# First layer and second norm of a Macaron block in two halves of the tokens, and a later load of the relative value table

## The diff under test

x comes in two transfers with a semaphore each, and the first norm's moments and roots go by halves. TensorE takes the first half of the tokens through up and down projection between the two halves of the first norm's transposes, then the second half; the second half's warming matmuls are four instead of three, and the first half's seven are gone. VectorE normalises the first half for the second norm ahead of the second half's residual, and does `left_queries` ahead of the second half's normalise. W1 and b1 are loaded by ScalarE's queue. `tv` is loaded after block 1's queries are loaded, not ahead of their stores.

```diff
-WARM_NORM, WARM_SPLIT, WARM_END = (7, 3), 8, 4
+WARM_NORM, WARM_SPLIT, WARM_END = 4, 8, 4
...
-            sp.dma_start(x_in, x_t).then_inc(x_loaded, 16)
-            for loads, loaded in ((cst_loads, cst_loaded), (up_loads, up_loaded), (relk_loads, relk_loaded), (down_loads, down_loaded),
+            for hf in range(2):
+                sp.dma_start(x_in[:, 2 * hf:2 * hf + 2, :], x_t[:, 2 * hf:2 * hf + 2, :]).then_inc(x_loaded[hf], 16)
+            for loads, loaded in ((cst_loads, cst_loaded), (relk_loads, relk_loaded), (down_loads, down_loaded),
...
-            sp.wait_ge(ext_made, 48)
-            sp.dma_start(tv[:], bass.AP(relv_ext.tensor, 0, [[HD, P], [1, TVW * HD]])).then_inc(tv_loaded, 16)
...
                 if n == 0:
                     sp.wait_ge(q_stored, N_STORED)
                     load_queries(sp, 1)
+                    sp.wait_ge(ext_made, 48)
+                    sp.dma_start(tv[:], bass.AP(relv_ext.tensor, 0, [[HD, P], [1, TVW * HD]])).then_inc(tv_loaded, 16)
...
+            transpose_half(0, 0)
+            pe.wait_ge(up_loaded, 16 * len(up_loads))
+            first_up(0)
+            transpose_half(0, 1)
+            pe.wait_ge(down_loaded, 16 * len(down_loads))
+            first_down(0)
+            first_up(1)
+            first_down(1)
+
             pe.wait_ge(qkv_loaded, 16 * len(qkv_loads))
-            for hf in range(2):
-                warm(WARM_NORM[hf], ps_x[:, S * hf:S * hf + S])
-                transpose_half(1, hf)
...
+            transpose_half(1, 0)
+            pe.wait_ge(xnT_made, 3)
+            pe.matmul(ps_s[:, S:S + HALF_S], wq_sb[:], xnT[1][:, 0:HALF_S], start=True, stop=True).then_inc(q_done, 1)
+            pe.matmul(ps_s[:, 2 * S:2 * S + HALF_S], wk_sb[:], xnT[1][:, 0:HALF_S], start=True, stop=True).then_inc(k_done, 1)
+            warm(WARM_NORM, ps_x[:, S:2 * S])
+            transpose_half(1, 1)
+            pe.wait_ge(xnT_made, 4)
+            pe.matmul(ps_s[:, 3 * S:3 * S + HALF_S], wk_sb[:], xnT[1][:, HALF_S:S], start=True, stop=True).then_inc(k_done, 1)
...
+            for dst, dram in up_loads:
+                act.dma_start(dst, dram).then_inc(up_loaded, 16)
             for hf in range(2):
                 copy_half(0, hf)
-            for hf in range(2):
                 for i in range(NC):
                     act.wait_ge(up_done, 2 * hf + i // 2 + 1)
...
-            dve.wait_ge(x_loaded, 16)
-            moments(0, x_in, range(NC))
-            normalise(0, x_in, range(NC))
+            halves = [range(0, 2), range(2, 4)]
+            for hf in range(2):
+                dve.wait_ge(x_loaded[hf], 16)
+                moments(0, x_in, halves[hf])
+            for hf in range(2):
+                normalise(0, x_in, halves[hf])
...
             first_residual(0)
             dve.wait_ge(x1_made, 1)
-            moments(1, x1, range(0, 2))
+            moments(1, x1, halves[0])
+            normalise(1, x1, halves[0])
             first_residual(1)
-            normalise(1, x1, range(0, 2))
             dve.wait_ge(x1_made, 2)
-            moments(1, x1, range(2, 4))
-            normalise(1, x1, range(2, 4))
+            moments(1, x1, halves[1])
             dve.wait_ge(qkv_loaded, 16 * len(qkv_loads))
             left_queries()
+            normalise(1, x1, halves[1])
...
-            root(1, 0, NC)
+            for hf in range(2):
+                root(1 + hf, 2 * hf, 2 * hf + 2)
```

## The computation

```python
x = x + 0.5 * ffn(layernorm(x))          # ffn: relu(x @ W1 + b1) @ W2 + b2, 128 -> 512 -> 128
x = x + attention(layernorm(x))
x = x + 0.5 * ffn(layernorm(x))

def attention(x):                        # 512 tokens, 16 heads of 8
    idx = clip(r[None, :] - r[:, None], -128, 128) + 128
    content = einsum('bhqd,bhkd->bhqk', q, k)
    relative = einsum('bhqd,qkd->bhqk', q, rel_k[idx])
    w = softmax((content + relative) / sqrt(8))
    out = einsum('bhqk,bhkd->bhqd', w, v) + einsum('bhqk,qkd->bhqd', w, rel_v[idx])
    return out @ Wo.T + bo
```

## The kernel as it stood

| what | value |
|---|---|
| median of 3 runs | 146.13 us (144.97 to 146.22) |
| the profiled execution: its time, span of its slowest core | 144.85 us, 142.7 us |
| spans of the eight cores | 138.7 to 142.7 us |
| TensorE matmul busy | 125.3 us (88% of the span) |
| VectorE, ScalarE, GpSimd busy | 112.2, 91.5, 31.2 us |
| chain that ended last: PE, DMA, SyncE's queue, VectorE, ScalarE | 65%, 9%, 8%, 7%, 6% |
| granted TensorE clock, 9 to 43 us and 50 to 143 us | 1.00 |
| granted TensorE clock, 43 to 50 us | 0.76 |
| DMA share, 22 to 27 us and 27 to 31 us | 0.81 and 0.91 |

### Profiler output for the unedited kernel

The page is one execution under the profiler, slowest core; times in us unless marked ns, Lnnn a source line. Parts: engine busy times, 40 slices in busy tenths (PEclk is TensorE's granted clock), DMA queues, the critical chain, the costliest instruction groups (busy, mean ns, idle before and its releaser), DMA issues.

```text
span 142.7 us, 6589 instructions; the slowest of 8 cores (138.7 to 142.7 us)
## 1 busy us (share of the span) xinstructions
PE 125.3 (88%) x3020; PEld 108.4 (76%) x3020; DVE 112.2 (79%) x162; ACT 91.5 (64%) x122; POOL 31.2 (22%) x48
## 2 busy tenths in 40 slices
PE   0089987979958999999999999999999999899773
PEld 0068954469948989988989999799889988797463
DVE  5387366925799499999989799999999999444822
ACT  3026717869863799989897669848957564921041
POOL 8439035004796000000000000062000016000220
PEclk9999999999996899999999999999999999999999
DMA  4695005982799192073000000000000000000001
GB/s 111 126 269 150 6 2 152 272 204 46 139 223 294 37 177 32 0 146 83 5 5 5 0 5 5 5 0 5 5 5 22 7 0 5 5 23 5 0 0 37
DMA packets 20650, 9.33 MB, mean 65 GB/s; under 512 B 14472, under 2 KB 20112, under 8 KB 20496
## 3 DMA queue, kind: packets, MB, share of 16 engines
q1 hardware_dynamic: 20624, 8.93, 27.2%
HBM read 6.30 MB, written 2.64 MB: 63 GB/s over the span
## 4 chain that ended last, share of the span: by engine, by line
PE 65%; DMA 9%; SPq 8%; DVE 7%; ACT 6%; issue 2%; POOL 1%; POOLq 0%; DVEq 0%; ACTq 0%
PE ps_s L444 10%; PE ps_s L437 8%; SPq L355 7%; PE ps_x L486 6%; PE ps_x L509 6%; PE ps_x L466 5%; PE ps_x L458 4%; DMA qq<-stack_q 4%; PE ps_s L574 4%; ACT weights L756 3%; DMA weights<-x 3%; PE ps_s L486 3%; PE ps_x L583 3%; PE ps_x L561 2%; PE ps_s L449 2%; DMA stack_q<-weights 2%
## 5 line engine op out<-in xcount | busy, mean ns | idle before, releaser
L748 ACT COPY weights<-ps_s 128x1024 f32<-128x1024 f32 x32 | 31.8, 1018 | 12.5 <-PE ps_s L444 10.8
L1067 DVE TENSOR_TENSOR weights<-weights,mb 128x2048 f32<-128x2048 f32 (+1 forms) x17 | 36.8, 2172 | 0.0
L756 ACT ACTIVATE weights<-weights 128x2048 f32<-128x2048 f32 (+1 forms) x17 | 30.8, 1817 | 3.5 <-DVE weights L1067 3.4
L437 PE MATMUL ps_s<-qh,k 128*128 128x64 bf16 x512 | 26.1, 195 | 2.6 <-DMA qq<-stack_q 2.0
L444 PE MATMUL ps_s<-qq,tr 128*128 128x32 bf16 x640 | 26.4, 194 | 0.5 <-issue 0.5
L437 PEld LDWEIGHTS ps_s<-qh,k 128*128 128x128 bf16 x512 | 21.5, 99 | 5.6 <-DMA qq<-stack_q 2.3
L444 PEld LDWEIGHTS ps_s<-qq,tr 128*128 128x128 bf16 x640 | 22.5, 100 | 0.6 <-issue 0.6
L1043 DVE TENSOR_TENSOR mtmp<-weights 128x1024 f32<-128x1024 f32 x15 | 19.3, 1289 | 3.6 <-ACT weights L748 3.5
L1320 POOL TENSOR_TENSOR rstd<-var,minus_half 128x1 f32<-128x1 f32 x4 | 2.6, 654 | 79.7 <-DVE var L1091 79.7
L509 PE MATMUL ps_x<-weights,tv 128*32 128x64 f32 x640 | 12.0, 221 | 0.2 <-ACT weights L756 0.2
L1058 DVE TENSOR_REDUCE top<-ps_x 128x4 f32<-128x512 f32 x16 | 10.9, 680 | 1.6 <-PE ps_x L458 1.6
(11 more groups left out here) (145 smaller groups left out, 189.2 us busy)
## 6 DMA issues: line engine op xcount, KB each, us to landing
tv<-relv_ext SPq DMA_DIRECT2D x1, 1536.0 KB, 9.8
qq<-stack_q SPq DMA_DIRECT2D x6, 256.0 KB, 5.0
stack_q<-weights SPq DMA_DIRECT2D x6, 192.0 KB, 3.1
qh<-stack_q SPq DMA_DIRECT2D x6, 128.0 KB, 4.8
weights<-stk SPq DMA_DIRECT2D x1, 576.0 KB, 7.7
stack_q<-weights SPq DMA_DIRECT2D x6, 96.0 KB, 6.3
w_sb<-w SPq DMA_DIRECT2D x2, 256.0 KB, 4.3
stack_q<-weights SPq DMA_DIRECT2D x3, 128.0 KB, 3.0
```

The lines of the kernel that those rows point to most:

```text
L437: pe.matmul(bank[:, 2 * UQ * a:2 * UQ * (a + 1)], k2[:, a, P * c:P * c + P], qh[:, g % 2, 2 * a:2 * a + 2, UQ * j:UQ * j + UQ], start=(a = ...
L748: act.copy(dst, src).then_inc(evacuated, 1)
L756: act.activation(v, v, ACT.Exp, scale=SCALE).then_inc(exped, 1)
L1067: dve.tensor_tensor(v, v, m, ALU.subtract).then_inc(shifted, 1)
```

## Expected

It took one chain on every core to bound the kernel up to 29 us, then almost wholly TensorE. Minus 2.0 us for the wait, minus 0.5 for the clock and 0 for the front gave 143.6 us, range 142.0 to 145.6.

## Measured

New time over old: 1.030, so slower.

The change makes the kernel slower: 150.73 us median of 4 runs (148.86 to 151.46) against 145.75 us (144.97 to 146.22), a ratio of 1.030 (95% interval 1.019 to 1.042). The profiled execution took 150.46 us; its slowest core, core 6, spans 148.2 us, and the eight cores 143.0 to 148.2 us, where before they spanned 138.7 to 142.7 us.

The account below looks back on a forecast made before the run.

Parts of the forecast that it names:

- the worth of the hole: TensorE's 1.98 us wait before 43.17 us for block 1's queries goes once tv is issued behind their loads: minus 2.0 us.
- the cost of the later tv: Loading tv after block 1's queries was put at no cost, since tv is needed first at about 62 us.
- the sum of the front: Stretch up to 29 us, from x to first scores: gains and losses cancel, 0, give or take 0.8 us.
- the low clock: Granted clock of 0.76 in the seven microseconds behind the wait for block 1's queries: minus 0.5 us.
- Half an x and half a root: Start of the first layer: working on half of x and half of the root starts it about 1.2 us sooner.
- The stops for the relus: First layer: TensorE's up matmuls stop 0.84 us for the last two relus in either half, taking about 1 to 1.5 us back.
- The half pace: First layer: stops for relus might keep TensorE at the first up half's pace, adding about 5 us, 148.5 us; slower 0.08.
- the second half's path: First layer, residual to normalise at 20.81 us: loses the other half's normalise, 0.60 us, and gains the left queries, 0.48 us.

## Looking back

### Why the prediction was wrong

It forecast 143.6 us, 2.5 us faster, and the kernel became about 4.4 us slower (the ratio of 1.030 on 145.75 us). Three steps failed: the worth of the hole, the cost of the later tv, which was put at nothing, and the sum of the front. Two causes of about equal weight make the loss. One is the front: TensorE takes the first layer in four pieces with stops between them, and on six of eight cores it does the first two pieces at half pace, so that the first matmuls of the scores come 3.2 us later as the mean of the cores. The other is the 1.5 MB table tv, whose bytes now cross the DMA engines while TensorE needs its next instructions: in block 1 it stops for them 2.3 us as the mean of the cores, and not at all before. With tv put back to its early place the ratio to before fell from 1.030 to 1.011; with the front of before and tv late it was 1.013. With 19 matmuls of zeros put into the front to keep TensorE at work, and tv late, it was 1.007; with these and tv early, 0.992.

**"The hole goes: minus 2.0 us, and minus 0.5 for the low clock."** The forecast took the wait for block 1's queries for a hole that closes when tv no longer goes ahead of their stores. The mechanism was right and the size was not. The stores did get out faster, 7.58 instead of 10.13 us on the slowest cores, and no core waited for block 1's queries any more. But 1.98 us was the wait of the one core that the page shows. Over the eight cores of before it is 1.53, 0.31, 0.89 and 1.98 us on four and nothing on the other four, a mean of 0.59 us. In the seven microseconds from 43 us on the granted clock was 0.76 on that one core and 1.00 on the other seven. And where the wait is absent, TensorE stands for VectorE's maximum a few instructions later, in the kernel before already: 1.33 or 1.34 us on cores 0, 3 and 4 and 1.17 us on core 6. Its row on core 0:

```profile
48.03 0.65 PE L466 MATMUL ps_x<-cst_sb,top 128*128 128x128 f32 x4 [1.33 <-DVE top L1058]
```

With tv's transfer left out altogether, no core stopped on issue in block 1 and none waited over 0.17 us for the queries, and yet the six cores at a granted clock of 0.99 or 1.00 spanned 140.8 us as a mean, for 141.0 us on the same cores before. The term was worth almost nothing.

**"tv is needed first at about 62 us and doesn't hurt."** This step failed outright: it put the cost of the later transfer at nothing. It asked when tv is needed and not what else the DMA engines carry at that time. Instructions come over them as well, 23 transfers of 0.38 MB in all, about 16 KB each. With tv and the second series of stores in one run, the DMA share was 0.97, and TensorE stopped 0.7 to 4.3 us in block 1; with the later tv alone one core worked 0.74 of five microseconds, and the granted clock behind that stop was 0.56. Without tv's bytes the stop was gone on every core. The later tv cost at the other end too: one core of the changed kernel waited 1.09 us for block 2's queries, whose stores stood behind tv. Before, tv lay between 21 and 31 us, and there the traffic cost less: five cores have a stop on issue of 0.46 to 1.55 us in the first scores, and four the waits above. The Trainium skill, page "Runtime: NRT & Kernel Launch", section "Instruction fetch mechanics", says that the sequencer fetches its instructions itself in 16 KiB blocks and that the cost of crossing a block boundary is "mostly hidden". The size agrees with this trace; the cost does not, where the engines are full.

That the stop is a want of instructions the traces show. In the three with tv late, the changed kernel's, that of tv moved alone and that with the matmuls of zeros, block 1 has 29 stops on issue. Every one ends 1.23 to 1.55 us after a block of instructions has landed, and all stand behind about 955 or about 1,211 of TensorE's recorded instructions. The block came late: on the 17 core traces that stop at the first place, its transfer began 3.9 to 7.1 us after TensorE had passed the place 256 records earlier, where without tv's transfer that took 0.3 to 2.1 us. Open is only why it began late: that it waits its turn behind the data is argued, since the traces do not hold the moment at which it was asked for.

**"Sum of the front: 0, give or take 0.8."** The forecast set an earlier start of the layer against the stops that the order by halves brings. It came out at plus 3.45 us on the slowest core and plus 3.2 us as the mean of the cores' first scores. Two terms of that sum were mis-sized, and a third was kept out of it:

- Half an x and half a root were to "start the layer about 1.2 us sooner": it was 0.2 us. The first half of x was not there sooner. VectorE's statistics of it began at 5.06 us, for the whole x at 4.51 us before; the 128 KB halves took 4.3 us from issue to landing where the 256 KB took 3.7 us, with W1's 256 KB under way beside them on a second queue.
- The stops for the relus were to take "about 1 to 1.5 us back": it was about 2.2 us. With every part at the quick pace on core 4 from the first down half on, the layer takes 11.57 us, 2.2 us more than the 9.34 us on the slowest core before; between its parts lie the second half's transposes, 0.59 and 0.93 us of waiting for the relus, and the pieces' own starts.
- The half pace stood in the forecast as the way to the other side, at 5 us and 148.5 us, with a chance of 0.08 for slower. It is real and smaller: 13.80 against 11.57 us, so 2.2 us, on six of eight cores; the other two went at the quick pace with the same instructions. The first up half already took 3.75 us on the slowest core before, and there TensorE worked on without a gap and was at the quick pace within the second up half. Now it stops, and on the six cores stays at half pace through the first down half, 3.76 us for 2.05 us, and into the second up half. What decides which cores get away the traces do not show.

That the pace was lost the matmuls of zeros show: with TensorE at work from 1.19 us on, every part ran in 1.9 to 2.05 us on all cores and the first scores came 3.7 us sooner. That the stops keep it low is argued: the kernel before, without stops, was at the quick pace behind 5 to 10 of its 48 passes on every core, but two cores of the changed kernel were quick in spite of the stops, and no run took the stops alone away. Of the 3.7 us, about 1.8 us are the first up half, which was slow in the kernel before too. The Trainium skill, page "TensorE: Matmul & The Clock Gate", Part 1, says that "the default state is throttled, and activity releases the throttle"; the rows agree, 0.47 us for a pass ahead and 0.24 us after (3.75 and 1.89 us for eight), a ratio of two. The granted clock reads 1.00 in this stretch all the same, so here the pace is seen in the durations alone.

**What was right:** the second half's path got shorter, as forecast: from its residual to the end of its normalise 3.01 us pass instead of 3.25 us, a gain of 0.24 us where 0.12 us had been forecast. Another 0.56 us fell away behind it, which the sum did not have; together they are nearly all of the 0.81 us that came back between the end of the layer and the first scores.

The 0.992 is not the worth of the order by halves. As an estimate, its stops cost the layer about 2.2 us (the second term above), 0.81 us come back behind it, and the quicker first up half gives about 1.8 us. That leaves the 0.4 us by which the first scores then came sooner than before, 28.0 for 28.4 us as the mean of the cores. Why that kernel gained about 1.1 us and not 0.4 is not shown, and matmuls of zeros in the kernel before were not run.

One thing more stays open. The granted clock also fell late in the changed kernel, on cores 3 and 6 to 0.50 from 142 to 144 us, and on core 6 a down projection of the last layer took 2.08 us there, for 1.16 us of the same shape earlier. That is about 0.9 us on the slowest core; no run was made on it.

### What to carry to other kernels

Splitting a stage so that two engines overlap also splits the stream of the engine that was busy, and the pieces may run slower than the whole: read the duration of one pass in each piece, not only the waits, and give the engine filler work if the pace drops. Then compare with a kernel before that has fillers too, or their gain is put down to the split. A large transfer has a second price besides when its data is needed: look at what the DMA engines carry while it runs, the engines' own instructions included, and put it where they have time. And read a wait that a change is to remove on all cores, with the wait that stands right behind it, before its length goes into a sum.

### What the runs showed that was not expected

- TensorE stops for its own instructions: not in block 1 without tv's transfer, up to 4.26 us with tv and the stores in one run, at a DMA share of 0.97. In all 29 stops it went on 1.23 to 1.55 us after a block of instructions had landed.
- The same program reached the quick pace on two cores by the first down half and on six only in the second up half, with the first scores between 29.9 and 32.5 us by core in one execution.
- Half of x took longer to land than all of x had, 4.3 for 3.7 us, with W1 asked for at the same time.
